# Attention probabilities copied out of PSUM one bank or two banks at a time

### What is the reference?

```python
def attention(emb, adj, H_v):                 # emb 4096x128, adj 4096x4096
    s = (emb @ H_v)[:, 0]
    mask = adj != 0.0
    logits = jnp.where(mask, adj * s[None, :], NEG_INF)
    alpha = jax.nn.softmax(logits, axis=1)
    alpha = jnp.where(mask, alpha, 0.0)
    return alpha @ emb
...
x = layernorm(x + gru_layer(x, adj))
x = layernorm(x + hyperbolic_layer(x, adj))
x = layernorm(x + attention(x, adj, H_v))
x = layernorm(x + mlp_rounds(x, adj))
```

### Which lines change?

The transposes of an even and an odd group now signal once, after the odd one. One ScalarE instruction copies both PSUM banks (128x1024) to SBUF and signals once. TensorE waits once per pair before it turns into the two banks again, and once per pair before it multiplies. The order of the work on TensorE, the number of banks and buffers, and the places of exponentials and masks in ScalarE's program are as before. The buffers of the four turned groups are the same part of `work`; the copy addresses it directly.

```diff
@@ -539,19 +539,21 @@
                     if g % (GROUPS // 2) == 0:
 
                         pe.wait_ge(probs_ready, b * (2 * QT) + (2 * k + 2 * g // GROUPS + 1))
-                    if not (first and n < TURN_BUFS):
-
-                        pe.wait_ge(turn_copied, b * (QT * GROUPS) + (n - TURN_BUFS + 1))
+                    if n % 2 == 0 and not (first and n < TURN_BUFS):
+
+                        pe.wait_ge(turn_copied, b * (QT * GROUPS // 2) + (n - TURN_BUFS) // 2 + 1)
                     row = ring[:, 2 * k:2 * k + 2, :, :].rearrange("p c q w -> p (c q w)")
                     for q in range(QT):
                         j = g * QT + q
                         last = nc.tensor.transpose(e[g % TURN_BUFS][:, q * P:(q + 1) * P],
                                                    row[:, j * P:(j + 1) * P], ident[:, :])
-                    last.then_inc(probs_turned, 1)
+                    if n % 2:
+                        last.then_inc(probs_turned, 1)
 
                 def aggregate_group(k, g):
                     n = k * GROUPS + g
-                    pe.wait_ge(turn_copied, b * (QT * GROUPS) + (n + 1))
+                    if n % 2 == 0:
+                        pe.wait_ge(turn_copied, b * (QT * GROUPS // 2) + n // 2 + 1)
                     for q in range(QT):
                         j = g * QT + q
                         last = mm(acc[:, bank, k * P:(k + 1) * P],
@@ -717,9 +719,11 @@
                 done = NORM_PAIRS[norm_pair(b - 1)] if b else ()
                 ends = b and done[-1] == b - 1
                 for k in range(QT):
-                    for g in range(GROUPS):
-                        act.wait_ge(probs_turned, (b * QT + k) * GROUPS + (g + 1))
-                        nc.scalar.activation(turned[g % TURN_BUFS][:, :], e[g % TURN_BUFS][:, :],
+                    for g in range(1, GROUPS, 2):
+                        act.wait_ge(probs_turned, (b * QT + k) * GROUPS // 2 + g // 2 + 1)
+                        i = g % TURN_BUFS - 1
+                        nc.scalar.activation(work[:, 2, i * BW:(i + 2) * BW],
+                                             epi[:, i:i + 2, :].rearrange("p i w -> p (i w)"),
                                              ACT.Copy).then_inc(turn_copied, 1)
 
                         n = b * QT + k
```

### Where does the old version spend its time?

How to read it: one execution, slowest core, us unless ns; L and a number is a source line. 1 busy time by engine, 2 the same in 40 slices (tenths; PEclk the granted TensorE clock), 3 DMA queues, 4 the chain that set the end, 5 groups by cost and what they waited for, 6 DMA issues and landing times.

```text
span 2051.8 us, 26801 instructions
## 1 busy us (share of the span) xinstructions
PE 1866.3 (91%) x9132; PEld 1448.6 (71%) x9132; DVE 1689.2 (82%) x2377; ACT 1381.4 (67%) x1289; POOL 0.9 (0%) x8
## 2 busy tenths in 40 slices
PE   7989988788871999989999999999999999999997
PEld 3555554465541998989877777788888888787776
DVE  0788887799987898989858888888888888889997
ACT  1645554555543999989967777777777777776664
POOL 0000000000000000000000000000000000000000
PEclk9999999899995999999999999999999999999998
DMA  9755565577760455545579888999999999999993
GB/s 394 295 213 207 189 226 199 183 257 253 257 222 1 165 185 170 179 165 185 168 253 333 332 331 330 343 341 336 346 340 343 345 345 346 344 345 341 348 345 138
DMA packets 75810, 545.44 MB, mean 266 GB/s; under 512 B 8544, under 2 KB 8544, under 8 KB 9824
## 3 DMA queue, kind: packets, MB, share of 16 engines
q1 hardware_dynamic: 75744, 544.51, 72.9%
HBM read 542.38 MB, written 2.10 MB: 265 GB/s over the span
## 4 chain that ended last, share of the span: by engine, by line
PE 54%; DVE 20%; ACT 14%; issue 11%; DMA 1%; DVEq 0%; SPq 0%; ACTq 0%
PE acc L369 45%; PE epi L369 6%; ACT ring L693 4%; DVE t L884 4%; ACT work L722 4%; ACT mask L704 3%; DVE adj_lo L884 3%; DVE sc L884 2%; PE epi L548 2%; ACT adj_hi L783 2%; DVE sc L887 2%; DVE work L884 2%; DVE stats L895 1%; DVE t L887 1%; DMA ring<-in_adj 1%
## 5 line engine op out<-in xcount | busy, mean ns | idle before, releaser
L884 DVE TENSOR_TENSOR adj_lo<-ring,adj_hi 128x2048 fp32r<-128x2048 f32 x383 | 872.2, 2290 | 176.0 <-ACT adj_hi L783 173.6
L783 ACT ACTIVATE adj_hi<-ring 128x2048 fp32r<-128x2048 f32 x383 | 729.7, 1912 | 98.3 <-PE acc L369 97.7
L369 PE MATMUL acc<-adj_hi,value_hi 128*128 128x512 f32 x1280 | 535.1, 418 | 4.8 <-DVE adj_lo L884 4.8
L369 PE MATMUL acc<-adj_lo,value_hi 128*128 128x512 f32 x1280 | 500.7, 391 | 0.0
L369 PE MATMUL acc<-adj_hi,value_lo 128*128 128x512 f32 x1280 | 500.6, 391 | 0.0
L369 PE MATMUL acc<-x_gru,work 128*128 128x128 f32 x2048 | 279.3, 280 | 24.5 <-ACT work L722 23.8
L369 PEld LDWEIGHTS acc<-adj_hi,value_hi 128*128 128x128 f32 x1280 | 241.2, 188 | 71.5 <-issue 24.5
L369 PEld LDWEIGHTS acc<-adj_lo,value_hi 128*128 128x128 f32 x1280 | 241.2, 188 | 66.2 <-issue 19.0
L369 PEld LDWEIGHTS acc<-x_gru,work 128*128 128x128 f32 x2048 | 250.6, 193 | 39.2 <-ACT work L722 38.4
L369 PEld LDWEIGHTS acc<-adj_hi,value_lo 128*128 128x128 f32 x1280 | 240.9, 188 | 51.1
L884 DVE TENSOR_TENSOR ring<-ring,xT 128x4096 f32<-128x4096 f32 x32 | 141.6, 4425 | 42.1 <-ACT mask L704 41.7
(11 more groups left out here) (137 smaller groups left out, 1719.2 us busy)
## 6 DMA issues: line engine op xcount, KB each, us to landing
ring<-in_adj SPq DMA_DIRECT2D x448, 1024.0 KB, 4.8
ring<-in_adj_rows SPq DMA_DIRECT2D x64, 1024.0 KB, 5.0
xT<-in_x_feats SPq DMA_DIRECT2D x1, 2048.0 KB, 26.5
out<-x_gru SPq DMA_DIRECT2D x8, 256.0 KB, 5.4
x_in<-in_x_nodes SPq DMA_DIRECT2D x1, 1792.0 KB, 9.0
w<-in_weights SPq DMA_DIRECT2D x1, 1024.0 KB, 13.0
x_in<-in_x_nodes SPq DMA_DIRECT2D x1, 256.0 KB, 3.1
brow<-in_rows SPq DMA_DIRECT2D x1, 256.0 KB, 13.9
```

Of the source, the lines that this page charges most:

```text
L369: return nc.tensor.matmul(o, lhsT, rhs, start=start, stop=stop)
L783: nc.scalar.activation(adj_hi[hi_buffer(p, c)][:, :, :], ring[:, c, :, :], ACT.Copy).then_inc(hi_ready, 1)
L884: return v.tensor_tensor(o, a, b, op)
```

### What were the times without the change?

| What | Value |
|---|---|
| time before, median of three | 2049.7 us |
| the profiled execution's own time | 2053.63 us |
| its span in the profile | 2051.8 us |
| attention's transposes, first and last start | 653.0 and 1041.3 us |
| TensorE busy, of 50 us from 750, 800 and 850 us | 46.41, 48.95, 46.20 us |
| ScalarE busy in the same stretches | 48.32, 47.92, 48.32 us |
| VectorE busy in the same stretches | 45.76, 44.84, 43.47 us |
| granted TensorE clock in the same stretches | 1.00 |
| copies out of PSUM (line 722), 256 of them | 142.2 us busy, 620 ns mean of one |

### What did the forecast say?

The prediction took ScalarE to set the attention's pace, narrowly ahead of TensorE. Almost no copy saving plus 8 us of added ScalarE idling (two thirds of 12 us) gave 2057 us, 8 times in 10 between 2046 and 2071.

### What happened to the run time?

Slower: a run takes 0.51% more time than it did.

The changed kernel took 2061.46 us (median, 2060.07 to 2065.06) against 2049.81 us (2047.16 to 2050.64) beside it: 11.65 us more, a ratio of 1.0051 with a 95% interval of 1.003 to 1.0072. It is slower, by about half a per cent.

A forecast was written before the change was run, and what follows sets the result against it.

The forecast's parts named there:

- Which engine sets the pace: In the attention, where a mask or exponential follows each pair: ScalarE at 2.85 us a pair, TensorE at 2.66 us.
- The long copy saves almost nothing: ScalarE's 128x1024 copy in the attention: 1.05 to 1.10 us expected, where two short copies take 1.07 us.
- 16 places without a mask (two per block), 8 us: ScalarE idles about 1.45 us instead of 0.71 there, 12 us in all; two thirds counted, 8 us.
- TensorE's waits for the copies would grow by as much as the time: TensorE's waits for copies in the attention, 38.4 us before, should grow by the same 8 us.
- The strongest other way: ScalarE alone sets the pace, saving 0.08 us in each of 128 pairs: 10 us less, 2040 us; faster, chance 0.15.

### Why was the prediction right?

The changed kernel was forecast at 2057 us (2046 to 2071), slower with a chance of 0.58; it took 2061.46 us, 11.65 us more than before. The main cause is the one forecast: with one signal per pair on both sides, the loop "TensorE turns, ScalarE copies, TensorE multiplies and turns" became longer at both ends, and ScalarE, which sets the pace over most of the stage, starved in it: it stood waiting with nothing else to do. ScalarE's waits for turned groups went from 25.0 to 44.8 us while its copies took 11.1 us less. The proof is in the parts. With ScalarE alone waiting for both groups the kernel before took 8.8 us more, with TensorE alone waiting for both copies 8.0 us more, and with both and two short copies 20.2 us more; and when TensorE turned three groups ahead of its products instead of two, the paired and the unpaired kernel took 2041.86 and 2043.06 us beside 2057.4 us of the kernel before on the same chip, ratios of 0.9922 and 0.9927. The forecast of 7 us more was about two thirds of what came; the terms behind it were less complete than the total makes it look.

Point by point:

- **Which engine sets the pace: right.** ScalarE was said to need 2.85 us a pair where TensorE needs 2.66 us. ScalarE was busy 48.32 of the 50 us from 750 us before, and 45.45 us after the change; the rest is partly its shorter copies, partly new waiting.
- **The long copy saves almost nothing: the term was mis-sized.** The prediction read the 0.48 us that the second short copy adds as pure streaming, and expected the long copy at 1.05 to 1.10 us; it takes 1.02 us. It is 0.43 us of streaming (999 ns against 572 ns for the shortest copies of 1024 and 512 columns, so 0.834 ns a column) and 0.05 us that one instruction more costs. Where a mask or an exponential follows each pair, two pairs take 5.69 us instead of 5.79 us. That holds for 10 of a block's 16 pairs (the other six stand in the places without a mask and at the block's end), so 80 pairs give back about 4 us. With the long copy split in two again, and the signals as in the change, the kernel took 8.5 us more than the changed one, across two jobs; in the traces the stage differs by 5.2 us. In the places without a mask the long copy also lets TensorE resume sooner: from pair to exponential it is 3.65 us and 3.61 us, against 3.81 us and 3.74 us with two copies. The Trainium skill, "ScalarE: Activation LUTs", section "What ACT_TABLE_LOAD costs", gives 0.833 ns per element; the trace agrees. It also says there that an instruction with immediate scale and bias takes a fixed 186 ns beside that and that back-to-back instructions overlap by about 93 ns. An estimate from these two figures has the merge save 0.09 us a pair; the trace shows 0.05 us, and the trace decides.
- **16 places without a mask (two per block), 8 us: right in kind, too small.** The idle time there is 1.68 us, not 1.45 us. What counts is the time from the pair before to the next exponential. In the four blocks without a square root it went from 2.84 to 3.65 us in the first place and from 3.33 to 3.61 us in the second; in the four blocks with one it grew by about 0.85 us in each of the two. Together that is 4 x (0.81 + 0.28) + 4 x 1.70 = 11.2 us. The last block has a third such place, another 0.3 us.
- **A term left out: the ends of the blocks.** TensorE finishes the last two products of a block before it turns the next block's first group, so its lead is gone there. The copy of the last pair, two products, two turns and then a pair copy follow each other. From the last pair's copy to the next exponential it is 4.98 us instead of 4.23 us, seven times, 5.3 us.
- **The sum.** 11.2 + 0.3 + 5.3 - 4 = 12.8 us, beside 11.65 us measured. The prediction had the first term alone, at 8 us; the two larger ones that it lacked, one of each sign, nearly cancelled, which was luck. In the traces the stage is 11.1 us longer, but it holds two things that are in none of these terms. The profiled execution of the kernel before has one stop of TensorE of 3.8 us; without it the stage would be 14.9 us longer.
- **The changed kernel's first block** is slower by 2.3 us beyond the terms: from the first exponential of the second row to that of the second block it takes 3.7 us more (48.98 us against 45.29 us), where the block after that takes 1.35 us more (46.65 us against 45.30 us). In it TensorE waited 3.26 us for its copy (2.07 us before), and its granted clock was 0.50 from 668 to 674 us, where the kernel before had 1.00 from 670 us on. With both signals paired and two short copies this did not happen (a wait of 2.07 us, and 1.00 from 669 us on), so it isn't a cost that every form of the pairing has. What is left, 14.9 - 2.3 = 12.6 us, is the sum. The layers ahead of the attention, which the change doesn't touch, were 2.3 us shorter in the changed kernel's profiled execution. The interval of the ratio, 1.003 to 1.0072, stands for 6.1 to 14.8 us, so the times alone can't settle terms of this size.
- **TensorE's waits for the copies would grow by as much as the time: right.** They went from 38.4 to 48.8 us, 10.4 us more.
- **The strongest other way, a net saving of the long copy with unchanged idling: wrong,** but its first half is there. The saving is real, about 4 us; the new waits are some four times as much.

What stays open: whether pairing is free when TensorE turns three groups ahead. The times of the two kernels (2041.86 and 2043.06 us) overlap in their ranges, but in the traces the paired one takes 45.06 us for the second block and the unpaired one 44.00 us, which the unpaired one's profiled execution loses again in a stop of nearly 4 us. Where these stops come from, and whether the slower first block of the changed kernel recurs, was not tried.

### What carries over to other kernels?

Before merging two signals into one, count both ends of the loop: the consumer starts late by the time of the second producer step, and the producer resumes late by the time of the second consumer step. At a lead of two groups and pairs of two, that took the whole slack, and the engine that sets the pace starved wherever it had no other work queued; with one group more of lead the pairing cost nothing that showed in the time, and both forms were faster. A stage boundary that drains the lead pays the longer loop each time, whatever the lead: 0.75 us at each block end here, with a lead of two and of three. The gain of a merged instruction is read from start to start of back-to-back instructions of two sizes, not from the length of one.

### What did the runs show that was not expected?

The kernel before had slack to win by one constant: a lead of three instead of two, with the same four banks and buffers, gave a ratio of 0.9927 (0.9911 to 0.9944) with unpaired copies.

A single stop of TensorE, put down to issue (time in which the engine waited for nothing that the profile shows), turned up in the profiled execution of the kernel before, and also in the unpaired kernel with a lead of three. In both it stands at the same place, in front of the first turned groups of the sixth block, and none of the five kernels with a signal per pair on either side has it. Whether it belongs to the unpaired form, and so to the time that the change was measured against, is not known. From the timeline of the kernel before:

```profile
903.45 1.80 PE L548 MATMUL epi<-ident,ring 128*128 128x128 f32 x12 [3.65 <-issue]
904.14 1.08 ACT L722 ACTIVATE work<-epi 128x512 f32<-128x512 f32 x2 [4.07 <-PE epi L548]
```

TensorE's granted clock is 1.00 up to 904 us, 0.50 to 0.51 from 905 to 908 us and 1.00 again from there on; the two levels are 1.2 and 2.4 GHz. So it fell to the lower one right after TensorE had stood still for about 3.7 us and had just begun again. Four transposes take 1.06 us at 906.75 us and 0.60 us at 908.67 us. TensorE's waits of the changed kernel for the copies, none over 1.7 us from 700 us on, left the clock at 1.00: every stretch of 50 us from 700 to 1000 us has 1.00.

The kernel before took 2049.72 us in one job and 2057.4 us in another, on another chip: 0.4%, about two thirds of what the change does. Only kernels of the same job were compared by ratio for that reason.
